# A four-layer recurrent and attention stack: scan steps one at a time, heads one at a time, row codes from the constants

### What does this kernel compute?

```
# layer 0, s: per sequence, feature d and state n (16 states)
delta = softplus(x_dbl[..., :64] @ W_dt + b_dt)
dA = delta * A ; dB_u = delta * u * B
dA_cumsum = exp(flip(cumsum(flip(shift(dA)))))
xs = cumsum(dB_u * dA_cumsum) / (dA_cumsum + 1e-12)
y = einsum('bldn,bln->bld', xs, C) + u * D
# layer 0, g: the two experts chosen for each token, each weighted 0.5
h = gelu(x @ W1 + b1) ; h = gelu(h @ W2 + b2) ; out = h @ W3 + b3      # 128 -> 512 -> 512 -> 128
# layers 1 and 3, attention
attn = softmax(einsum('nqhd,nkhd->nqkh', q, k) / sqrt(8), axis=-2)
z = einsum('nqkh,nkhd->nqhd', attn, v).reshape(n, s, d)
```

### What was edited?

- Layer 0: two scan steps come ahead of the blocks, and the other 30 one by one, at every third quarter of a block. 22 of the 32 scatters stay in `scan_inputs`; GpSimd issues the other ten at the start of the next stage. All first weights are fetched before the wait for the scatters. A PSUM bank holds two groups of hidden sums, so six are in flight instead of three. ScalarE makes the decays of one step at a time, each behind a table preload.
- Attention (layers 1 and 3): heads one by one instead of in pairs. The lead falls from 25 to 16 tiles. Bank 7 is copied out once a head (256 columns instead of 512), and values and denominators lie interleaved, so that one DMA takes both. The last reciprocal becomes a logarithm and an exponential on ScalarE.
- The row codes are copied from the constants by VectorE in `sort_tokens`; their three DMAs, two of them in stages of their own, are gone.

```diff
 def scan_inputs(...):
-            pool.wait_ge(arrivals.coded, 16)
             pool.wait_ge(arrivals.filled, 16)
-            for j in range(NT):
-                for k in range(TOP0):
-                    nc.gpsimd.indirect_dma_start(slots_dram, ...).then_inc(arrivals.scattered, 16)
+            for j in range(EARLY_TILES):            # EARLY_TILES = 11
+                scatter_tile(kit, arrivals, sorted_rows, places, slots_dram, j)
 def sort_tokens(...):
+            nc.vector.tensor_copy(tokens.rearrange("p k j n -> p (k j) n")[:, :, P:P + 1].bitcast(U32),
+                                  kit.c("codes")[:, 0:top * NT].unsqueeze(2))
 def experts_and_scan(...):
-    def scan_steps(i, half):
-        return [k for k in range(n_steps) if 3 * k // 2 == 2 * i + half]
+    LEAD = 2
+    def hidden_bank(g):
+        return kit.bank(g // 2 % HIDDEN)[:, g % 2 * ROWS0:(g % 2 + 1) * ROWS0]
+    def scan_steps(i, quarter):
+        return [k for k in range(LEAD, n_steps) if 3 * (k - LEAD) + 1 == 4 * i + quarter]
 # sync
-            for b in range(2):
-                fetch(0, b)
+            for n in range(3):
+                for b in range(2):
+                    fetch(n, b)
             sp.wait_ge(arrivals.scattered, 16 * TOP0 * NT)
 # tensor
-                if g >= HIDDEN:
-                    pe.wait_ge(gelu_done, g - HIDDEN + 1)
+                if g >= 2 * HIDDEN and g % 2 == 0:
+                    pe.wait_ge(gelu_done, g - 2 * HIDDEN + 2)
+            for k in range(LEAD):
+                spread_step(k)
...
-                for k in scan_steps(i, 1):
-                    spread_step(k)
+                    for k in scan_steps(i, {0: 1, 1: 2, 3: 3}[m]) if m != 2 else ():
+                        spread_step(k)
 # scalar
-                act.wait_ge(hidden, g + 1)
+                act.wait_ge(hidden, g // 2 * 2 + 2)
-                    if k == steps[0]:
-                        nc.scalar.preload_act_table_set("exp_and_others")
+                nc.scalar.preload_act_table_set("exp_and_others")    # each step
+            for k in range(LEAD + 1):
+                decays(k)
 # gpsimd
+            for j in range(EARLY_TILES, NT):
+                scatter_tile(kit, arrivals, sorted_rows, places, slots_dram, j)
+            for k in range(LEAD):
+                add_step(k)
 def attention(...):
-    pairs = [(b, h) for b in range(BATCH) for h in range(0, HEADS, 2)]
-    AHEAD = PAIR_TILES + 9                       # 25
-    LAG = 2                                      # groups of two tiles
+    heads = [(b, h) for b in range(BATCH) for h in range(HEADS)]
+    AHEAD = 2 * KT                               # 16
+    LAG = 4                                      # tiles
+        def place(g):                            # half of the partitions, stack
+            return g // 2 % 2, (g // 4 * 2 + g % 2) % STACKS
-            nc.scalar.activation(evac[:, p % 2], kit.bank(7), ACT.Copy).then_inc(evacuated, 1)
+            nc.scalar.activation(evac[:, g % 2], kit.bank(7)[:, 0:QUARTER], ACT.Copy).then_inc(evacuated, 1)
-                    pe.wait_ge(stacked[r], 16 * 4 * PARTS * (p // STACKS + 1))
+                    pe.wait_ge(stacked[half][r], 16 * 2 * PARTS * (g // HELD + 1))
 # vector: reciprocal and product of three pieces; now of two, and for the last 32 rows, on scalar
+            nc.scalar.activation(of, of, ACT.Ln).then_inc(logged, 1)
+            act.wait_ge(logged, 1)
+            nc.scalar.activation(of, of, ACT.Exp, scale=-1.0).then_inc(last_inverted, 1)
 # sync, store
-                    for dst, r in ((kit.slot(out), row), (den, row + DH)):
-                        sp.dma_start(dst[DH * h:DH * h + DH, at:at + CH], evac[r:r + DH, p % 2]).then_inc(stored[p % 2], 16)
+                    sp.dma_start(out_and_den[DH * h:DH * h + DH, :, at:at + QUARTER],
+                                 evac[row:row + 2 * DH, g % 2]).then_inc(stored[g % 2], 16)
 # layers 0, 1, 3
-            act.dma_start(tokens...[:, :, P:P + 1], codes_dram.unsqueeze(2), ...).then_inc(arrivals.coded, 16)
-    start_codes(kit, "c1", arrivals.coded1, tokens, codes_dram)
-    start_codes(kit, "c3", arrivals.coded3, tokens, codes_dram[:, 0:NT])
```

More of the change, by code:

```diff
@@ L68 @@
     ("eps_wkv", 128, 1), ("start", 128, 16), ("zero", 128, 1), ("earlier", 128, 128), ("first_tile", 128, 128), ("count", 128, 32),
+    ("codes", 128, 32),
 ])
@@ L287, in _, with scatter_tile @@
                         nc.vector.tensor_copy(kit.chunk(dst, c), kit.bank(i % 8)).then_inc(by_dve, 1)
+EARLY_TILES = 11
+def scatter_tile(kit, arrivals, sorted_rows, places, slots_dram, j):
+    for k in range(TOP0):
+        kit.nc.gpsimd.indirect_dma_start(slots_dram, bass.IndirectOffsetOnAxis(ap=places[:, k, j:j + 1], axis=0),
+                                         sorted_rows[:, k, j, :], None).then_inc(arrivals.scattered, 16)
 def scan_inputs(kit, arrivals, sorted_rows, places, slots_dram, later_tables, xn, low, delta, suffix, rows, stacked, rest, du, y):
@@ L860, in gelu, with decays, decays_of @@
                 g = group[0]
-                act.wait_ge(hidden, g + 1)
-                nc.scalar.activation(out, kit.bank(g % HIDDEN)[:, 0:ROWS0], ACT.Gelu, bias=bias).then_inc(gelu_done, 1)
+                act.wait_ge(hidden, g // 2 * 2 + 2)
+                nc.scalar.activation(out, hidden_bank(g), ACT.Gelu, bias=bias).then_inc(gelu_done, 1)
                 group[0] = g + 1
[L865 to L869, removed]
-                    if k == steps[0]:
-                        nc.scalar.preload_act_table_set("exp_and_others")
[L872 to L876, removed]
+            def decays(k):
+                if k >= 3:
+                    act.wait_ge(shared, k - 2)
+                nc.scalar.preload_act_table_set("exp_and_others")
+                of = slice(k % 2 * SEQ, (k % 2 + 1) * SEQ)
+                nc.scalar.activation(decay[k % 3], kit.slot(delta)[:, of], ACT.Exp,
+                                     scale=a_neg[:, k // 2:k // 2 + 1]).then_inc(decay_ready, 1)
+                nc.scalar.activation(share[k % 3], kit.slot(suffix)[:, of], ACT.Tanh, bias=kit.c("half_log_eps"),
+                                     scale=a_half[:, k // 2:k // 2 + 1]).then_inc(share_ready, 1)
+            def decays_of(i, quarter):
+                for k in scan_steps(i, quarter):
+                    if k + 1 < n_steps:
+                        decays(k + 1)
+            for k in range(LEAD + 1):
+                decays(k)
             for i in range(n_blocks + 2):
-                steps = scan_steps(i + 1, 0) + scan_steps(i + 1, 1)
-                if i == 0:
-                    decays(scan_steps(0, 0) + scan_steps(0, 1))
+                decays_of(i, 0)
                 if i < n_blocks:
@@ L889, in _ @@
                         gelu(second_hidden[(i - 1) % 2][:, m], w[:, HB * HID + m:HB * HID + m + 1])
-                    if m == 1 and steps:
-                        decays(steps)
+                    for quarter in {1: (1, 2), 3: (3,)}.get(m, ()):
+                        decays_of(i, quarter)
         @block.vector
@@ L924, in take_result @@
                                         kit.bank(3)[:, 0:ROWS0].rearrange("p (h n) -> p h n", n=P), bias, ALU.add).then_inc(taken, 1)
+            for k in range(LEAD):
+                scan_step(k)
             take_rows(0)
             for i in range(n_blocks + 2):
[L928 to L933, removed]
+                for quarter in range(4):
+                    if quarter == 2 and i + 1 < n_blocks:
+                        take_rows(i + 1)
+                    for k in scan_steps(i, quarter):
+                        scan_step(k)
                 if i >= 2:
@@ L951, in give_back @@
                                                  rows_out[b % 2][:, h * P:(h + 1) * P], None).then_inc(arrivals.returned[b % 2], 16)
+            for j in range(EARLY_TILES, NT):
+                scatter_tile(kit, arrivals, sorted_rows, places, slots_dram, j)
+            for k in range(LEAD):
+                add_step(k)
             for i in range(n_blocks + 2):
-                for k in scan_steps(i, 0) + scan_steps(i, 1):
-                    add_step(k)
+                for quarter in range(4):
+                    for k in scan_steps(i, quarter):
+                        add_step(k)
                 if i >= 2:
@@ L1091, in attention @@
     scale = 1.0 / float(np.sqrt(np.float32(DH)))
-    pairs = [(b, h) for b in range(BATCH) for h in range(0, HEADS, 2)]
-    n_pairs = len(pairs)
-    PAIR_TILES = 2 * KT
-    n_tiles = PAIR_TILES * n_pairs
-    AHEAD = PAIR_TILES + 9
-    LAG = 2
+    heads = [(b, h) for b in range(BATCH) for h in range(HEADS)]
+    n_heads = len(heads)
+    n_tiles = KT * n_heads
+    AHEAD = 2 * KT
+    LAG = 4
     RING = 16
+    QUARTER = SEQ // 4
+    HELD = 2 * STACKS
     probs = flat_slots(kit, work, 4).rearrange("p (r t) -> p r t", t=CH)
-    evac = kit.slot(sums)[:, 0:2 * CH].rearrange("p (r t) -> p r t", t=CH)
```

(153 more changed lines are left out.)

89 lines of the change are left out of this document (30 added, 59 removed).

### What did one profiled run look like?

The page is one execution under the profiler, slowest core; times in us unless marked ns, Lnnn a source line. Parts: engine busy times, 40 slices in busy tenths (PEclk is TensorE's granted clock), DMA queues, the critical chain, the costliest instruction groups (busy, mean ns, idle before and its releaser), DMA issues. The chain is left out here.

```text
span 2023.9 us, 30931 instructions
## 1 busy us (share of the span) xinstructions
PE 1635.3 (81%) x11260; PEld 841.4 (42%) x11260; DVE 1349.1 (67%) x1758; ACT 1047.3 (52%) x1785; POOL 492.1 (24%) x627
## 2 busy tenths in 40 slices
PE   4268998976499999969589698499999956796995
PEld 2047776764212222248357343212222213255773
DVE  2556656653599999935356454499999945587444
ACT  2356666643259999932223223449999942200223
POOL 0724444540134443416000000123223303000121
PEclk8679999997679999989799598769999977897897
DMA  5433444421132221036200000032221000100231
GB/s 167 137 119 120 146 146 139 131 74 43 19 43 38 37 36 29 16 106 194 82 0 1 0 0 0 11 41 28 32 32 22 11 6 21 46 0 3 86 115 50
DMA packets 82408, 117.88 MB, mean 58 GB/s; under 512 B 29264, under 2 KB 55888, under 8 KB 78704
## 3 DMA queue, kind: packets, MB, share of 16 engines
q1 hardware_dynamic: 63280, 98.54, 19.6%
q0 software_dynamic: 14656, 13.81, 2.3%
q10 hardware_dynamic: 4320, 3.55, 0.7%
HBM read 84.23 MB, written 22.39 MB: 53 GB/s over the span
## 5 line engine op out<-in xcount | busy, mean ns | idle before, releaser
L1291 ACT ACTIVATE slots<-psum 128x512 f32<-128x512 f32 x1024 | 556.4, 596 | 107.7 <-PE psum L1170 91.1
L1231 DVE TENSOR_REDUCE scratch<-psum 128x1 f32<-128x1024 f32 x512 | 587.1, 1217 | 26.4 <-PE psum L1156 24.6
L1156 PE MATMUL psum<-slots 48*128 48x512 bf16 x1024 | 333.1, 410 | 45.7 <-DMA slots<-experts 35.0
L1135 PE MATMUL psum<-slots 128*32 128x256 f32 x4096 | 327.0, 392 | 13.1 <-ACT slots L1144 13.1
L1170 PE MATMUL psum<-slots 51*128 51x512 bf16 x1024 | 312.6, 386 | 0.2
L790 PE MATMUL psum<-slots,experts 128*128 128x256 f32 x920 | 222.1, 398 | 11.7 <-ACT slots L862 11.7
L790 PEld LDWEIGHTS psum<-slots,experts 128*128 128x128 f32 x920 | 180.2, 201 | 46.4 <-ACT slots L862 14.9
L1156 PEld LDWEIGHTS psum<-slots 48*128 48x128 bf16 x1024 | 60.4, 95 | 287.2 <-DVE scratch L1231 198.4
L1135 PEld LDWEIGHTS psum<-slots 128*32 128x32 f32 x4096 | 82.4, 108 | 230.6 <-ACT slots L1291 120.8
L1208 POOL DMA_DIRECT2D slots<-scratch x256 | 144.9, 576 | 54.1 <-DVE scratch L1221 48.7
L2040 POOL DMA_INDIRECT results<-slots x76 | 72.7, 957 | 307.0 <-DVE slots L1898 234.3
(11 more groups left out here) (304 smaller groups left out, 2478.7 us busy)
## 6 DMA issues: line engine op xcount, KB each, us to landing
experts<-experts_in SPq DMA_DIRECT2D x23, 1026.0 KB, 5.1
experts<-experts_in SPq DMA_DIRECT2D x23, 384.0 KB, 3.6
experts<-experts_in SPq DMA_DIRECT2D x15, 578.0 KB, 4.1
slots<-slots SPq DMA_DIRECT2D x61, 129.0 KB, 3.2
experts<-experts_in SPq DMA_DIRECT2D x23, 320.0 KB, 3.0
slots<-experts SPq DMA_DIRECT2D x128, 48.0 KB
experts<-experts_in SPq DMA_DIRECT2D x23, 258.0 KB, 3.4
slots<-results SPq DMA_DIRECT2D x20, 256.0 KB, 4.6
```

Source lines behind the costliest of these rows:

```text
L1135: last = nc.tensor.matmul(kit.bank(7)[32 * j:32 * j + 32, at:at + CH // 2], v[:, KT * b + t, h:h + 2, :], probs[:, (4 * g + j) % RING, at: ...
L1156: last = nc.tensor.matmul(kit.bank(2 * (n % 2) + c), qs[rows, r, t * P:(t + 1) * P], ks[rows, r, c * CH:(c + 1) * CH], start=True, stop=True)
L1231: nc.vector.tensor_reduce(neg_max[:, p % 2, a, t:t + 1], wide_a(n), AX.X, ALU.max, negate=True).then_inc(maxed, 1)
L1291: nc.scalar.activation(probs[:, u % RING, :], bank_b(u), ACT.Exp, scale=scale).then_inc(exped, 1)
```

### What were the times without the change?

| | |
|---|---|
| median of three runs | 2031.59 us |
| the profiled execution: its own time, its span | 2025.89 us, 2023.9 us |
| TensorE busy in the span | 1635.3 us (81%) |
| VectorE | 1349.1 us (67%) |
| ScalarE | 1047.3 us (52%) |
| GpSimd | 492.1 us (24%) |
| mean granted TensorE clock | 0.873 of full speed |

### What was expected?

TensorE was taken to pace layer 0's blocks, VectorE's reduces and ScalarE's exponentials together the attention. Gains of 25 (blocks) + 34 (two attentions) + 2 (codes and stages) = 61 us gave 1970 us, range 1940 to 2005 us.

### Did it help?

The edit saved 4.2% of the run time.

The kernel after the change takes 1941.55 us in the median (1934.79 to 1950.58, four runs), against 2029.8 us before (2018.83 to 2033.72, with a fourth run). The ratio is 0.9576, with a 95% interval from 0.952 to 0.9632: 88 us less. The profiled execution of after took 1934.79 us, with a span of 1932.9 us.

What follows compares the result with a forecast made beforehand.

Steps and rivals of the forecast that it cites:

- about 30 us of TensorE's idle time: Layer 0's blocks: even steps and six groups in flight should remove most of TensorE's idle time, about 30 us.
- two waits (27.2 and 11.7 us): Layer 0's blocks: TensorE idles 27.2 us at the spreads for VectorE and 11.7 us at the hidden sums for ScalarE.
- 5 us back for the ten scatters: Layer 0's first block needs all ten moved scatters, each taking more than the mean 1.16 us: a loss of 5 us.
- 2 us to the removed loads of codes and their stages: Two removed stages and the codes' load: an estimated gain of 2 us together.
- each attention 17 us: Layers 1 and 3: 17 us gained per attention, 34 us in all, if maxima arrive within 8 tiles of a head's end.
- ScalarE's end would move with its start: Attention: a lead of 16 tiles starts ScalarE 10.3 us earlier, and its end moves with that.
- the forecast's own 1.17 us: Attention: time per tile from first reduce to first exponential pass, 29.1 us for 25 tiles, about 1.17 us each.
- 4 us back for sixteen more evacuations: Each attention: sixteen more evacuations, with a wait each, cost about 4 us.
- 4.2 us for the first head's fewer loads: Each attention's start: the first head waits for 6 loads instead of 12, at 0.71 us each, gaining 4.2 us.
- 6.8 us for the end of the stage: Each attention's end: four stores less give 2.8 us, replacing the last reciprocal by two short ScalarE operations some 4 us.
- Its way to the other side: Strongest counter-case: 64 heads wait 1 us each on maxima, decay steps eat the blocks' gain; about 2035 us, no separate chance.
- layer 0's 25 us: Layer 0's blocks: net gain of 25 us, about 30 us of idle time less 5 us for the scatters.

### Why the forecast fell short of the gain

The main cause of the result is layer 0's blocks, 47.0 of the 91 us between the two profiles; with layer 0's part of the change alone the kernel took 1979.02 us against 2028.31 us before. It comes from two parts that are worth little apart in the blocks. With two groups of hidden sums per bank alone the kernel took 2024.92 us, 5 us less than before, and the blocks 3.7 us less, as the waits for VectorE at the spreads of B and C stayed (29.9 us). With everything but the two groups per bank the kernel took 1988.74 us, 47 us more than the full change, and the blocks only 1.6 us less than before. There the waits for VectorE at the spreads were down to 4.2 us, but each single step holds ScalarE for 4.9 us with its two table loads, and TensorE, three groups ahead at most, waited 33.6 us for it. With both, TensorE was idle 31.4 us less and, on a higher granted clock (0.98 instead of 0.94), busy 15.1 us less. Its idle time in the blocks was 42.4 us before, 37.0 with the two groups per bank alone, 44.5 with all but them, and 11.0 with both. Which of layer 0's other edits ended the waits for VectorE is not shown: no run parts the steps one by one from the two steps ahead of the blocks, the ten scatters moved and the earlier weights.

Point by point:

- The forecast took about 30 us of TensorE's idle time out of the blocks. The size was right, 31.4 us, but it was read off two waits (27.2 and 11.7 us) as if each edit removed its own. The runs show one gain that needs both parts: even steps without the six groups would have traded the waits for VectorE for as many for ScalarE. As the forecast did not reckon with that trade, the size is in part luck.
- It left the clock out of that sum. With fewer idle stretches the granted clock in the blocks rose from 0.94 to 0.98, and TensorE's busy time for as many matmuls fell by 15.1 us. This term, which the sum did not have, is what most of the miss in layer 0 is made of.
- It took 5 us back for the ten scatters moved behind the stage boundary. From the first matmul to the first hidden matmul of the blocks it is 93.4 us after and 92.7 us before: 0.7 us. The scatters did cost what was feared: the ten took 14.7 instead of 12.3 us from first to last, 1.19 us each on the mean instead of 0.96, GpSimd stood still for 4.5 us ahead of them, and the last one ended 7.0 us later after the first matmul. But the stage boundary and the first weights no longer stand behind them, and from the end of the last scatter to the first hidden matmul it is 4.8 us instead of 11.2.
- It gave 2 us to the removed loads of codes and their stages. This step failed: before, the first load held the next issue on ScalarE's queue for 13.0 us, and without it the first matmul came at 8.8 instead of 21.9 us. With the codes alone taken from the constants the kernel took 2019.17 us, 10.5 us less.
- It gave each attention 17 us if the maxima arrived in time. They did: the scores that need them waited 0.1 us in all. But the stretches with the attentions gave 9.0 and 15.2 us. The step that failed is that ScalarE's end would move with its start. Measured from the stage's first matmul, ScalarE began 10.5 us earlier for its shorter lead (nine tiles at the forecast's own 1.17 us are 10.5 us, where it wrote 10.3), and then stood still, 4.4 us in layer 1 and 7.1 us in layer 3, for stores queued behind 84 loads; behind the wait in layer 1 the granted clock was 0.50 for some 9 us. With the stores issued three heads earlier the kernel took 1925.82 us, 16 us less than the change, and each attention's main stretch shrank by some 9 us.
- It took 4 us back for sixteen more evacuations. With the stores earlier, and so without that wait, the main stretch, from the first matmul to the last evacuation, is 10.2 us shorter than before in layer 1 and 11.8 us in layer 3, about all that the lead of nine tiles fewer could give. So they took nothing that can be seen: 32 short evacuations of 0.39 us stand against 16 of 0.60 us.
- It gave 4.2 us for the first head's fewer loads, which is 4.3 and 4.2 us in the traces. It gave 6.8 us for the end of the stage, and in layer 3 the end is 8.5 us shorter, 1.8 of them for the removed stage behind it. In layer 1 it was 3.4 us, because eight issues for the next stage stood in the sync queue from 804.64 us, and it came to the last four stores only at 810.35 us, 3.6 us after ScalarE had the sums ready.
- Its way to the other side, 1 us of waiting in each of the 64 heads and layer 0's 25 us eaten, was put at about 2035 us; its own terms (61 - 64 - 25) make 2060 us. The first half did not happen. The second did where the groups in flight stayed three, and the six groups are what prevented it.

The timeline of after at the end of layer 1's attention:

```profile
784.39 18.92 SPq L1290 DMA_DIRECT2D slots<-slots  x9
...
804.64 3.65 SPq L2050 DMA_DIRECT2D experts<-experts_in  x4
806.39 0.38 ACT L1166 ACTIVATE slots<-psum 128x256 f32<-128x256 f32 x1 [1.46 <-PE psum L1158]
...
808.33 1.97 SPq L2053 DMA_DIRECT2D slots<-slots  x4
810.35 2.92 SPq L1290 DMA_DIRECT2D slots<-slots  x4
```

The terms as measured in the two profiles are 47 us for the blocks, 24 us for the attentions (9.0 and 15.2, the latter with 1.8 us of the removed stage in it), 13 us for the start, and 7 us spread over stages that the change hardly touches. The last are within what these stages differ by from one profile to another, as the last section shows.

### What carries over to other kernels?

Where two engines take turns at holding up a third, do not add their waits up: removing one alone may only hand the wait to the other, and the gain comes with the second edit. Where the engine that waits is TensorE, look at the granted clock behind each idle stretch and count what it costs too. When a pipeline's lead is shortened, list every queue whose order was laid out for the old lead, the queue of loads and stores among them, and reckon when each entry is issued.

### What did the runs show of the hardware that was not expected?

- An issue of a load of 4096 single values took 0.66 us, and the next issue on the same queue 13.01 us; without the load that issue took 0.59 us. The cost shows on the instruction behind the one that causes it.
- The stages behind layer 3's attention, with the same work, took 364.2 us in the profile before, 359.1 after, 371.8 with the earlier stores, 368.9 with the codes alone and 357.9 us with layer 0's part alone. The granted clock there was 0.82, 0.84, 0.82, 0.81 and 0.85 in the same order. So a difference of up to 14 us between two single executions can come from this stretch alone, and is not the change's.
- A table load on ScalarE took 1.28 us, began 0.02 us after the activation ahead of it had ended (168.72 + 0.47, then 169.21), and the activation behind it began 0.02 us after its end (169.21 + 1.28, then 170.51). The Trainium skill, in ScalarE: Activation LUTs, section What ACT_TABLE_LOAD costs, puts the load at 1283 ns, which agrees, and a switch of sets at 2.66 us with a drain; here a switch cost the engine 1.3 us, and the measurement decides.
